# A three-hop graph layer with residual and normalisation: products with W in fp32, and the loads of x and A spread over three queues

## Chip, cores and metric

One Trainium2 chip (trn2), one core. The metric is device microseconds of the kernel, the median of several runs; lower is better. Beside that there is one profiled execution, from which all rows below come.

## What is computed

The reference, cut to what matters (x is 1354 x 128, A = adj is 1354 x 1354 with entries 0 or 1, W1 to W3 are 128 x 128, all fp32):

```python
A2 = A @ A
A3 = A2 @ A
f1 = A @ x @ W1
f2 = A2 @ x @ W2
f3 = A3 @ x @ W3
return layernorm(x + (f1 + f2 + f3) / 3.0, axis=-1, eps=1e-5)
```

## The kernel before

It never forms A2 or A3. It works from the right: v0 = x·W3, v1 = x·W2 + A·v0, v2 = x·W1 + A·v1, and the sum of the three terms is A·v2. So there are three passes over A (p = 0, 1, 2), each of 11 row tiles times 11 inner blocks of 128 x 128.

**Tiling.** The 1354 rows are split over G = 4 groups of 32 partitions (Q = 32): group g holds rows from g x 352 on, and row tile t (T = 11 of them) takes 32 rows from each group. Columns are split the same way, so a row tile of A lies in `a_nat[:, t]` as 128 partitions x 4 column groups x 352. Each group's load (`a_dmas`) fills 32 partitions with up to 4 pieces of 352 or 298 numbers a row. In the last two tiles (t >= TF = 9) the last group has only 10 rows left in all; `a_rest` loads these and a memset fills the pad.

**Precision.** A's entries are exact in fp32r. v0, v1 and v2 are split into a high part (a ScalarE copy that rounds to fp32r) and a low part (the difference, from VectorE or GpSimd), which stand side by side, so that one matmul of 256 columns multiplies a block of A with both (L545); the two halves are added afterwards (L368). x, transposed (`x_t`), and the W's (`w_pair`) are split in the same way. For v0 each row tile takes four products of 128 columns in one PSUM region (L519 to L521). For x·W2 and x·W1, which begin the sums of passes 0 and 1, `times_w` makes two products of 256 columns (L508, L509), 22 such pairs in all.

**Stages of a row tile of A.** Loads into `a_nat`; VectorE transposes 32 x 32 blocks into `a_turned` (`turn_a`, L343, two buffers); ScalarE copies to fp32r into `a_t` (`store_at`, L268); TensorE (PE) multiplies. A result tile n goes PE, VectorE's sum (`add_up`, L368), ScalarE's rounding (`high`, L301), GpSimd's difference (L257), and is then an inner block of the next pass. Semaphores count all of it.

**What sets the order.** Each engine runs a list written out by hand. PE's is `order`: pass 0 takes row tiles as they come (it waits for `at_ready`), and between two of them PE does parts of the first four tiles of pass 1 for which v1 is there, up to SPARE = 7 blocks at a time. VectorE alternates `add_up(n)` and `turn_a(n + 3)`, ScalarE `store_at(n + 2)` and `high(n)`. Behind their own work both check that A has no low words (`check_low`); if it had, a general version in fp32 would run behind the fast one. It doesn't run with these inputs.

**Queues.** SyncE issues x (4 loads), W3 and all of A (44 loads, groups in the order 0, 2, 1, 3). GpSimd's software queue carries the last rows of x, W1 and W2 and the last rows of A. The output goes out over SyncE and GpSimd.

**Opening.** PE runs WARM = 8 matmuls on zeros, then the 11 transposes of x (L503) when x, its last rows, the identity and the pad are there, then v0.

Of the kernel before, what the change touches and what calls it, by code (L numbers as in the profile page):

```python
# [28 lines left out]
def gnn_resnorm(nc: bass.Bass, x: bass.AP, adj: bass.AP, w1: bass.AP, w2: bass.AP, w3: bass.AP, out: bass.AP):  # L29
# [14 lines left out]
    with ExitStack() as ctx:  # L44
# [35 lines left out]
        g_xt = sb("g_xt", [P, 2, P], F32R)  # L80
# [183 lines left out]
        def _(act):  # L264
# [16 lines left out]
            act.wait_ge(w3_in, 16)
            nc.scalar.activation(w_pair[:, 2, 0, :], w_sb[:, 2, :], ACT.Copy).then_inc(w_high, 1)
            for i, (a, b) in enumerate(XG):
                act.wait_ge(xt_done, i + 1)
                nc.scalar.activation(x_t[:, a:b, 0, :], in_bank(xt_ps[i], b - a), ACT.Copy).then_inc(xt_high, 1)
# [40 lines left out]
        def _(dve):  # L326
            nc.vector.memset(warm[:], 0.0).then_inc(warm_ready, 1)
            nc.vector.memset(eps[:], EPS).then_inc(consts_ready, 1)
            nc.vector.memset(ones[:], 1.0).then_inc(consts_ready, 1)
# [270 lines left out]
```

## Time and profile before

| | us |
|---|---|
| median of 3 runs | 77.02 |
| lowest, highest | 76.77, 77.37 |
| the profiled execution's own time | 77.73 |
| its span, first to last instruction | 75.9 |
| PE busy in it | 66.7 |
| VectorE (DVE), ScalarE (ACT), GpSimd (POOL) busy | 51.4, 38.7, 18.2 |

In the rows, PE is a matmul, PEld its weight load, which overlaps; SPq and POOLq are the queues of instructions on SyncE and GpSimd. Matmuls are pipelined, so the time of one is longer than the distance between two: count rows of many by their number. A row of the timeline may stand for several instructions (xN). L numbers are lines of the kernel before.

### The profile page before, as it was taken

How to read it: one execution, taken by the hardware profiler on the slowest of the kernel's cores; microseconds unless marked ns; L12 is line 12 of the kernel's file. 1: busy time of each engine (PE TensorE's matmuls, PEld its weight loads, DVE VectorE, ACT ScalarE, POOL GpSimd, SP SyncE). 2: the span in 40 equal slices, each digit the busy share in tenths (PEclk: the TensorE clock that was granted, in tenths of full speed). 3: DMA queues.
4: the chain of work that ended last, by engine and by line, in shares of the span. 5: the costliest groups of instructions: out<-in, count | busy, mean ns of one | idle time of the engine just before them, and what ended most of it. 6: DMA issues, size and time to landing. Idle time of an engine off the chain costs nothing.

```text
span 75.9 us, 1359 instructions
## 1 busy us (share of the span) xinstructions
PE 66.7 (88%) x472; PEld 63.4 (84%) x472; DVE 51.4 (68%) x123; ACT 38.7 (51%) x78; POOL 18.2 (24%) x41
## 2 busy tenths in 40 slices
PE   3954999999999999999999999999999999997000
PEld 1304799999999999999999999999999999996000
DVE  2901493833738999969996539992299887877900
ACT  6101711930962888884787429998179522121300
POOL 5697000300002022222223113345520003003010
PEclk9999999999999999999999999999999999999995
DMA  0999999999999999998000000000000003104321
GB/s 8 249 232 244 222 238 242 245 245 245 245 243 246 250 241 247 248 256 189 8 13 0 0 0 0 0 0 4 9 0 0 0 0 78 25 0 106 75 58 40
DMA packets 9190, 9.02 MB, mean 119 GB/s; under 512 B 1090, under 2 KB 9118, under 8 KB 9182
## 3 DMA queue, kind: packets, MB, share of 16 engines
q1 hardware_dynamic: 8862, 8.61, 50.6%
q0 software_dynamic: 320, 0.31, 1.6%
q8 instruction: 4, 0.07, 0.4%
q14 instruction: 4, 0.03, 0.1%
HBM read 8.22 MB, written 0.69 MB: 117 GB/s over the span
## 4 chain that ended last, share of the span: by engine, by line
PE 80%; DMA 6%; issue 5%; SPq 2%; DVE 1%; POOL 1%; POOLq 1%
PE bank L545 55%; PE bank L520 13%; DMA x_sb<-in_x_dram 6%; PE bank L508 4%; PE bank L509 4%; PE bank L503 3%; SPq L213 2%; POOL out_dram L261 1%; POOLq L44 1%; DVE t_sb L400 0%; DVE y_sb L392 0%; DVE stats L412 0%; DVE moments L416 0%; PE bank L553 0%; DVE y_sb L407 0%
## 5 line engine op out<-in xcount | busy, mean ns | idle before, releaser
L545 PE MATMUL bank<-v_even,a_t 128*128 128x256 f32 x242 | 32.1, 289 | 0.0
L545 PEld LDWEIGHTS bank<-v_even,a_t 128*128 128x128 f32 x242 | 30.9, 198 | 0.0
L343 DVE STREAM_TRANSPOSE a_turned<-a_nat 128x1408 f32<-128x1408 f32 x11 | 17.9, 1631 | 0.6 <-DMA a_nat<-in_adj_dram 0.5
L268 ACT ACTIVATE a_t<-a_turned 128x1408 fp32r<-128x1408 f32 x11 | 15.2, 1379 | 5.0 <-DVE a_turned L343 5.0
L545 PE MATMUL bank<-v_odd,a_t 128*128 128x256 f32 x121 | 17.1, 283 | 0.0
L545 PEld LDWEIGHTS bank<-v_odd,a_t 128*128 128x128 f32 x121 | 15.7, 192 | 0.0
L368 DVE TENSOR_REDUCE u_sb<-bank 128x128 f32<-128x256 f32 x22 | 8.7, 409 | 7.3 <-PE bank L545 7.2
L257 POOL TENSOR_TENSOR v_odd<-u_sb,v_odd 128x128 fp32r<-128x128 f32 x11 | 5.1, 465 | 24.2 <-ACT v_odd L301 24.2
L520 PEld LDWEIGHTS bank<-w_pair,x_t 128*128 128x128 f32 x44 | 9.5, 332 | 0.4 <-issue 0.4
L520 PE MATMUL bank<-w_pair,x_t 128*128 128x128 f32 x44 | 9.6, 416 | 0.0
L275 ACT ACTIVATE low_out<-a_nat 128x704 bf16<-128x704 uint16 x12 | 9.3, 779 | 0.1
L373 DVE TENSOR_REDUCE low_sum<-a_nat 128x1 f32<-128x704 uint16 x10 | 8.6, 875 | 0.0
L313 ACT ACTIVATE std<-moments,eps 128x1 f32<-128x1 f32 x11 | 3.2, 293 | 9.1 <-DVE moments L416 9.1
L257 POOL TENSOR_TENSOR v_even<-u_sb,v_even 128x128 fp32r<-128x128 f32 x11 | 5.0, 464 | 7.3 <-ACT v_even L301 7.3
L508 PE MATMUL bank<-w_pair,x_t 128*128 128x256 f32 x22 | 6.7, 312 | 0.0
L509 PE MATMUL bank<-w_pair,x_t 128*128 128x256 f32 x22 | 6.6, 307 | 0.0
L261 POOL DMA_DIRECT2D out_dram<-y_sb x3 | 1.7, 580 | 14.4 <-DVE y_sb L392 14.4
L301 ACT ACTIVATE v_even<-u_sb 128x128 fp32r<-128x128 f32 x11 | 3.2, 305 | 4.0 <-DVE u_sb L368 3.8
L356 DVE TENSOR_TENSOR v_even<-bank,v_even 128x512 fp32r<-128x512 f32 (+1 forms) x3 | 1.9, 648 | 4.5 <-ACT v_even L288 4.5
L288 ACT ACTIVATE v_even<-bank 128x512 fp32r<-128x512 f32 (+1 forms) x3 | 1.7, 562 | 6.4 <-PE bank L520 6.4
L508 PEld LDWEIGHTS bank<-w_pair,x_t 128*128 128x128 f32 x22 | 4.8, 217 | 0.0
L509 PEld LDWEIGHTS bank<-w_pair,x_t 128*128 128x128 f32 x22 | 4.8, 217 | 0.0
(40 smaller groups left out, 46.9 us busy)
## 6 DMA issues: line engine op xcount, KB each, us to landing
a_nat<-in_adj_dram SPq DMA_DIRECT2D x27, 176.0 KB, 8.8
a_nat<-in_adj_dram SPq DMA_DIRECT2D x9, 149.0 KB, 9.7
a_nat<-in_adj_dram SPq DMA_DIRECT2D x6, 132.0 KB, 10.3
x_sb<-in_x_dram SPq DMA_DIRECT2D x3, 176.0 KB, 3.3
out_dram<-y_sb SPq DMA_DIRECT2D x5, 64.0 KB
out_dram<-y_sb SPq DMA_DIRECT2D x5, 48.0 KB
a_nat<-in_adj_dram SPq DMA_DIRECT2D x2, 111.8 KB, 10.1
x_sb<-in_x_dram SPq DMA_DIRECT2D x1, 144.0 KB, 4.3
```

What stands on the lines that cost most here:

```text
L257: nc.gpsimd.tensor_tensor(v[p + 1][:, t, 1, :], u_sb[:, n % SLOTS, :], v[p + 1][:, t, 0, :].bitcast(F32), ALU.subtract).then_inc(low_ready, 1)
L268: nc.scalar.activation(a_t[:, t, :, :], a_turned[:, t % NT, :, :], ACT.Copy).then_inc(at_ready, 1)
L275: nc.scalar.activation(low_out[:, :], low_words(i), ACT.Copy, accum_out=low_sum[:, i:i + 1]).then_inc(lowsum_act, 1)
L301: nc.scalar.activation(v[p + 1][:, t, 0, :], u_sb[:, n % SLOTS, :], ACT.Copy).then_inc(high_ready, 1)
L313: nc.scalar.activation(std[:, t:t + 1], moments[:, t, 1:2], ACT.Sqrt, bias=eps[:, :]).then_inc(std_ready, 1)
L343: nc.vector.transpose(a_turned[:, t % NT, :, :].rearrange("p s (h r) -> p h s r", r=Q), a_nat[:, t, :, :].rearrange("p h (s c) -> p h s c" ...
L368: nc.vector.tensor_reduce(u_sb[:, n % SLOTS, :], bank[bank_of(n)][:, 0:2 * F].rearrange("p (h f) -> p f h", h=2), AX.X, ALU.add).then_inc( ...
L373: nc.vector.tensor_reduce(low_sum[:, i:i + 1], low_words(i), AX.X, ALU.max).then_inc(lowsum_dve, 1)
L508: nc.tensor.matmul(ps, x_t[:, t, 0, :], w_pair[:, w, :, :].rearrange("p h f -> p (h f)"), start=True, stop=False)
L509: return nc.tensor.matmul(ps, x_t[:, t, 1, :], w_pair[:, w, :, :].rearrange("p h f -> p (h f)"), start=False, stop=stop)
L520: mm = nc.tensor.matmul(v0_ps[i][:, (t - a) * F:(t - a + 1) * F], x_t[:, t, h // 2, :], w_pair[:, 2, h % 2, :], start=(h == 0), stop=(h == 3))
L545: mm = nc.tensor.matmul(ps, a_t[:, t, s, :], v[p][:, s, :, :].rearrange("p h f -> p (h f)"), start=(p == 2 and s == 0), stop=(s == T - 1))
```

## The change

- Products with W in fp32: `x_t` is one fp32 copy, and `w_pair` is gone with its rounding, its differences and their waits. v0 takes one fp32 product of 128 columns per row tile, and so does the begin of a sum in passes 0 and 1, which fills only the first 128 columns.
- x: groups 0 and 1 from SyncE, 2 and 3 from ScalarE, which also loads W3, then groups 2 and 3 of A's row tiles 0 and 1 (EARLY = 2), then W1 and W2.
- A: groups 0 and 1 from SyncE for all tiles; groups 2 and 3 of tiles 2 to 10 from GpSimd. `turn_a` waits for both halves. `a_rest` moves to SyncE, behind tile 8.
- The memsets of the pads move from GpSimd to VectorE. WARM is 10 instead of 8.

```diff
-WARM = 8
+WARM = 10
+EARLY = 2
@@ sync
-            for dst, src in x_dmas:
+            for dst, src in x_dmas[:G // 2]:
                 sp.dma_start(dst, src).then_inc(x_in, 16)
-            sp.dma_start(w_sb[:, 2, :], w3).then_inc(w3_in, 16)
             for t in range(T):
-                tile = a_dmas(t)
-                for g in (0, 2, 1, 3):
-                    dst, src = tile[g]
+                for dst, src in a_dmas(t)[:G // 2]:
                     sp.dma_start(dst, src).then_inc(a_in[t], 16)
+                if t == TF - 1:
+                    sp.wait_ge(pads_ready, 2)
+                    for dst, src in a_rest:
+                        sp.dma_start(dst, src).then_inc(a_rest_in, 16)
@@ gpsimd
-            for i, w in enumerate((w1, w2)):
-                pool.dma_start(w_sb[:, i, :], w).then_inc(w12_in, 16)
-            for dst, src in a_rest:
-                pool.dma_start(dst, src).then_inc(a_rest_in, 16)
-            pool.wait_ge(w_high, 2)
-            pool.wait_ge(w12_in, 32)
-            nc.gpsimd.tensor_tensor(w_pair[:, 0:2, 1, :], w_sb[:, 0:2, :], w_pair[:, 0:2, 0, :].bitcast(F32),
-                                    ALU.subtract).then_inc(w12_ready, 1)
+            for t in range(EARLY, T):
+                for dst, src in a_dmas(t)[G // 2:]:
+                    pool.dma_start(dst, src).then_inc(a_right_in[t], 16)
@@ scalar
+            for dst, src in x_dmas[G // 2:]:
+                act.dma_start(dst, src).then_inc(x_in, 16)
+            act.dma_start(w_sb[:, 2, :], w3).then_inc(w3_in, 16)
+            for t in range(EARLY):
+                for dst, src in a_dmas(t)[G // 2:]:
+                    act.dma_start(dst, src).then_inc(a_in[t], 16)
+            for i, w in enumerate((w1, w2)):
+                act.dma_start(w_sb[:, i, :], w).then_inc(w12_in, 16)
@@ vector
             def turn_a(t):
-                dve.wait_ge(a_in[t], 16 * G)
+                dve.wait_ge(a_in[t], 16 * (G if t < EARLY else G // 2))
+                if t >= EARLY:
+                    dve.wait_ge(a_right_in[t], 16 * (G // 2))
@@ tensor
-                    for h in range(4):
-                        mm = nc.tensor.matmul(v0_ps[i][:, (t - a) * F:(t - a + 1) * F], x_t[:, t, h // 2, :],
-                                              w_pair[:, 2, h % 2, :], start=(h == 0), stop=(h == 3))
+                    mm = nc.tensor.matmul(v0_ps[i][:, (t - a) * F:(t - a + 1) * F], x_t[:, t, :], w_sb[:, 2, :],
+                                          start=True, stop=True)
-            pe.wait_ge(w12_ready, 1)
+            pe.wait_ge(w12_in, 32)
-                        times_w(ps, t, 1 - p, False)
+                        nc.tensor.matmul(ps[:, 0:F], x_t[:, t, :], w_sb[:, 1 - p, :], start=True, stop=False,
+                                         skip_group_check=True)
```

How the instructions stand now. On PE, the start of the program after the change: warm-up on `warm`, transposes of `x_sb`, v0 (L503, x_t with W3), the W products (L518) of tiles 0 to 3, then the first two row tiles of A (L529).

```order
2 L486 MATMUL bank<-warm 128x512 x9
3 L494 MATMUL bank<-ident,x_sb 128x128 [waits x_in,x_rest_in,pads_ready,ident_ready]
4 L494 MATMUL bank<-ident,x_sb 128x128 x10
5 L503 MATMUL bank<-w_sb,x_t 128x128 [waits xt_ready,w3_in]
6 L503 MATMUL bank<-w_sb,x_t 128x128 x3
7 L503 MATMUL bank<-w_sb,x_t 128x128 [waits xt_ready]
8 L503 MATMUL bank<-w_sb,x_t 128x128 x3
9 L503 MATMUL bank<-w_sb,x_t 128x128 [waits xt_ready]
10 L503 MATMUL bank<-w_sb,x_t 128x128 x2
11 L518 MATMUL bank<-w_sb,x_t 128x128 [waits w12_in]
12 L518 MATMUL bank<-w_sb,x_t 128x128 x3
13 L529 MATMUL bank<-v_even,a_t 128x256 [waits v0_ready,at_ready]
```

The 44 products of v0 are 11, and PE waits for the arrival of W1 and W2 themselves (`w12_in`) ahead of the first row tile of A, where it waited for GpSimd's difference (`w12_ready`).

On ScalarE, the start of its list before:

```order
1 L280 ACT_TABLE_LOAD
2 L280 ACTIVATE std<-eps 128x1 [waits consts_ready]
3 L282 ACTIVATE w_pair<-w_sb 128x128 [waits w3_in]
4 L285 ACTIVATE x_t<-bank 128x4x128 [waits xt_done] x2
5 L285 ACTIVATE x_t<-bank 128x3x128 [waits xt_done]
```

and after, where nine loads stand ahead of its table load:

```order
1 L272 DMA x_sb<-in_x_dram 32x11x128
2 L272 DMA x_sb<-in_x_dram 32x9x128
3 L273 DMA w_sb<-in_L_gnn_W_dram 128x128
4 L276 DMA a_nat<-in_adj_dram 32x4x352
5 L276 DMA a_nat<-in_adj_dram 32x4x298
6 L276 DMA a_nat<-in_adj_dram 32x4x352
7 L276 DMA a_nat<-in_adj_dram 32x4x298
8 L278 DMA w_sb<-in_L_gnn_W_dram 128x128 x2
9 L280 ACT_TABLE_LOAD
10 L280 ACTIVATE std<-eps 128x1 [waits consts_ready]
11 L283 ACTIVATE x_t<-bank 128x512 [waits xt_done] x2
```

W1 and W2 are the last two loads of ScalarE's queue, behind 1034 KB of x, W3 and A. On SyncE, after the change, the whole list of loads:

```order
L213 DMA x_sb<-in_x_dram 32x11x128 x2
L216 DMA a_nat<-in_adj_dram 32x4x352 x18
L220 DMA a_nat<-in_adj_dram 10x352 [waits pads_ready]
L220 DMA a_nat<-in_adj_dram 10x352 x2
L220 DMA a_nat<-in_adj_dram 10x298
L216 DMA a_nat<-in_adj_dram 32x3x352 x4
```

Of the 44 loads of A 22 are left here (groups 0 and 1), and the 4 small ones have come; GpSimd's list has 18 loads of A in place of W1, W2 and the 4 small ones, all ahead of its first difference.

## Rows read from the trace of the kernel before

**Rows 1.** The page: busy time, slices of the span, bytes, the chain by engine

```profile
PE 66.7 (88%) x472; PEld 63.4 (84%) x472; DVE 51.4 (68%) x123; ACT 38.7 (51%) x78; POOL 18.2 (24%) x41
...
PE   3954999999999999999999999999999999997000
...
PEclk9999999999999999999999999999999999999995
...
GB/s 8 249 232 244 222 238 242 245 245 245 245 243 246 250 241 247 248 256 189 8 13 0 0 0 0 0 0 4 9 0 0 0 0 78 25 0 106 75 58 40
...
HBM read 8.22 MB, written 0.69 MB: 117 GB/s over the span
...
PE 80%; DMA 6%; issue 5%; SPq 2%; DVE 1%; POOL 1%; POOLq 1%
```

**Rows 2.** The chain in order of time: start us, us, what

```profile
2.19 4.25 DMA x_sb<-in_x_dram
...
19.44 0.21 PE bank L508
...
24.29 0.12 PE bank L508
```

**Rows 3.** Timeline of the opening: start us, us, engine line op, out<-in xcount

```profile
0.74 1.28 ACT L280 ACT_TABLE_LOAD   x1 [0.74 <-PEq L589]
...
0.74 1.91 SPq L213 DMA_DIRECT2D x_sb<-in_x_dram  x4
...
1.20 3.59 PE L495 MATMUL bank<-warm 128*128 128x512 bf16 x8 [1.20 <-DVE warm L327]
...
3.86 1.14 POOL L247 DMA_DIRECT2D w_sb<-in_L_gnn_W_dram  x2 [0.30 <-POOL a_nat L244]
...
6.69 2.58 PE L503 MATMUL bank<-ident,x_sb 128*128 128x128 f32 x11 [1.90 <-DMA x_sb<-in_x_dram]
...
8.45 0.69 DVE L351 TENSOR_TENSOR x_t<-bank,x_t 128x512 fp32r<-128x512 f32 x1 [0.93 <-ACT x_t L285]
...
9.28 9.62 PE L520 MATMUL bank<-w_pair,x_t 128*128 128x128 f32 x44
...
23.87 0.46 POOL L257 TENSOR_TENSOR v_odd<-u_sb,v_odd 128x128 fp32r<-128x128 f32 x1 [9.18 <-ACT v_odd L301]
```

**Rows 4.** Timeline of PE at the end

```profile
65.61 4.22 PE L545 MATMUL bank<-v_even,a_t 128*128 128x256 f32 x33
```

**Rows 5.** Timeline of the last row tiles of A, VectorE, ScalarE and PE

```profile
27.09 1.62 DVE L343 STREAM_TRANSPOSE a_turned<-a_nat 128x1408 f32<-128x1408 f32 x1
...
28.95 1.62 DVE L343 STREAM_TRANSPOSE a_turned<-a_nat 128x1408 f32<-128x1408 f32 x1
...
33.44 1.65 DVE L343 STREAM_TRANSPOSE a_turned<-a_nat 128x1408 f32<-128x1408 f32 x1 [0.54 <-DMA a_nat<-in_adj_dram]
...
37.32 1.63 DVE L343 STREAM_TRANSPOSE a_turned<-a_nat 128x1408 f32<-128x1408 f32 x1
...
38.98 1.38 ACT L268 ACTIVATE a_t<-a_turned 128x1408 fp32r<-128x1408 f32 x1 [0.28 <-DVE a_turned L343]
...
41.16 1.48 PE L545 MATMUL bank<-v_even,a_t 128*128 128x256 f32 x11
```

**Rows 6.** Windows: stretch, length, busy us of each engine, PEclk, DMA share, GB/s

```profile
2.00:3.00 1.00, 1.00 (x4) 0.42 (x3) 1.00 (x1) 0.22 (x2) 0.66 (x4) 1.00 0.99 278
...
6.00:7.00 1.00, 0.31 (x2) 0.34 (x3) 0.00 (x0) 0.12 (x1) 1.00 (x3) 1.00 1.05 244
7.00:8.00 1.00, 1.00 (x7) 1.00 (x6) 0.29 (x1) 0.38 (x2) 0.07 (x1) 1.00 1.08 239
...
14.00:20.00 6.00, 6.00 (x29) 6.00 (x30) 3.07 (x5) 2.79 (x4) 0.69 (x1) 1.00 1.09 244
```

**Rows 7.** The page's DMA issues: KB each, median us from issue to landing

```profile
w_sb<-in_L_gnn_W_dram POOLq DMA_DIRECT2D x2, 64.0 KB, 4.5
...
a_nat<-in_adj_dram POOLq DMA_DIRECT2D x3, 13.8 KB, 6.2
```

More of the change, by code:

```diff
@@ L56, in gnn_resnorm @@
         x_sb = sb("x_sb", [P, T, F], F32)
-        x_t = sb("x_t", [P, T, 2, P], F32R)
+        x_t = sb("x_t", [P, T, P], F32)
         w_sb = sb("w_sb", [P, 3, F], F32)
-        w_pair = sb("w_pair", [P, 3, 2, F], F32R)
         v_even = sb("v_even", [P, T, 2, F], F32R)
@@ L79, in gnn_resnorm @@
         g_factor = [sb(f"g_factor{i}", [P, T, F], F32) for i in range(2)]
[L80 removed]
+        g_xt = sb("g_xt", [P, P], F32)
         a_stage = a_turned[:, 0, :, :]
@@ L143, in gnn_resnorm @@
             sem, ("warm_ready", "ident_ready", "pads_ready", "columns_ready", "consts_ready"))
-        x_in, x_rest_in, w3_in, w12_in, w_high, w_ready, w12_ready = map(
-            sem, ("x_in", "x_rest_in", "w3_in", "w12_in", "w_high", "w_ready", "w12_ready"))
+        x_in, x_rest_in, w3_in, w12_in = map(sem, ("x_in", "x_rest_in", "w3_in", "w12_in"))
         a_rest_in = sem("a_rest_in")
         a_in = [sem(f"a_in{t}") for t in range(T)]
-        xt_done, xt_high, xt_ready = map(sem, ("xt_done", "xt_high", "xt_ready"))
+        a_right_in = [sem(f"a_right_in{t}") for t in range(T)]
+        xt_done, xt_ready = map(sem, ("xt_done", "xt_ready"))
         v0_done, v0_high, v0_ready = map(sem, ("v0_done", "v0_high", "v0_ready"))
@@ L276, in check_low @@
                                      accum_out=low_sum[:, i:i + 1]).then_inc(lowsum_act, 1)
+            for dst, src in x_dmas[G // 2:]:
[6 more added lines that the diff above has]
+                act.dma_start(w_sb[:, i, :], w).then_inc(w12_in, 16)
             act.wait_ge(consts_ready, 1)
             nc.scalar.activation(std[:, 0:1], eps[:, :], ACT.Sqrt)
[L281 to L282 removed]
             for i, (a, b) in enumerate(XG):
                 act.wait_ge(xt_done, i + 1)
[L285 removed]
+                nc.scalar.activation(x_t[:, a:b, :], in_bank(xt_ps[i], b - a), ACT.Copy).then_inc(xt_ready, 1)
             for i, (a, b) in enumerate(XG):
@@ L327, in _ @@
             nc.vector.memset(warm[:], 0.0).then_inc(warm_ready, 1)
+            nc.vector.memset(x_sb[(G - 1) * Q:, TF:, :], 0.0).then_inc(pads_ready, 1)
             nc.vector.memset(eps[:], EPS).then_inc(consts_ready, 1)
             nc.vector.memset(ones[:], 1.0).then_inc(consts_ready, 1)
+            nc.vector.memset(a_nat[:, TF:, G - 1, :], 0.0).then_inc(pads_ready, 1)
             nc.vector.memset(a_nat[(G - 1) * Q:, 0:TF, :, TAIL:], 0.0).then_inc(columns_ready, 1)
@@ L344, in turn_a @@
                                     a_nat[:, t, :, :].rearrange("p h (s c) -> p h s c", c=Q)).then_inc(at_turned, 1)
-            dve.wait_ge(w_high, 1)
-            nc.vector.tensor_tensor(w_pair[:, 2, 1, :], w_sb[:, 2, :], w_pair[:, 2, 0, :].bitcast(F32),
-                                    ALU.subtract).then_inc(w_ready, 1)
-            for i, (a, b) in enumerate(XG):
-                dve.wait_ge(xt_high, i + 1)
-                nc.vector.tensor_tensor(x_t[:, a:b, 1, :], in_bank(xt_ps[i], b - a), x_t[:, a:b, 0, :].bitcast(F32),
-                                        ALU.subtract).then_inc(xt_ready, 1)
             turn_a(0)
@@ L462, in _ @@
                         if q < 3:
-                            nc.vector.tensor_copy(g_xt[:, :, :], x_t[:, bass.ds(t, 1), :, :].rearrange(
-                                "p o h n -> p (o h) n").bitcast(F32)).then_inc(g_x, 1)
+                            nc.vector.tensor_copy(g_xt[:, :], x_t[:, bass.ds(t, 1), :].rearrange("p o n -> p (o n)")
+                                                  ).then_inc(g_x, 1)
                         if q >= 1:
@@ L504, in _ @@
                 mm.then_inc(xt_done, 1)
-            def times_w(ps, t, w, stop):
-                nc.tensor.matmul(ps, x_t[:, t, 0, :], w_pair[:, w, :, :].rearrange("p h f -> p (h f)"), start=True, stop=False)
-                return nc.tensor.matmul(ps, x_t[:, t, 1, :], w_pair[:, w, :, :].rearrange("p h f -> p (h f)"),
-                                        start=False, stop=stop)
-            pe.wait_ge(w_ready, 1)
+            pe.wait_ge(w3_in, 16)
             for i, (a, b) in enumerate(XG):
@@ L545, in _ @@
                     mm = nc.tensor.matmul(ps, a_t[:, t, s, :], v[p][:, s, :, :].rearrange("p h f -> p (h f)"),
-                                          start=(p == 2 and s == 0), stop=(s == T - 1))
+                                          start=(p == 2 and s == 0), stop=(s == T - 1), skip_group_check=p < 2)
                 if s1 == T:
@@ L566, in _ @@
                             pe.wait_ge(g_x, m + 1)
-                            for h in range(2):
-                                mm = nc.tensor.matmul(ps[:, 0:2 * F], g_xt[:, h, :],
-                                                      w_pair[:, 2 - q, :, :].rearrange("p h f -> p (h f)"),
-                                                      start=(h == 0), stop=(q == 0 and h == 1))
+                            mm = nc.tensor.matmul(ps[:, 0:F], g_xt[:, :], w_sb[:, 2 - q, :], start=True, stop=(q == 0))
                         if q >= 1:
```

18 lines of the change are left out of this document (5 added, 13 removed).

## The prediction

> **What bounds the kernel now.** I read the page first, for who is busy when [rows 1]: TensorE (PE) is busy 66.7 us of 75.9, all nines from the fifth to the thirty-sixth slice, the chain that ended last is 80% PE and 6% DMA, and loads run at some 245 GB/s from 2 us to about 36 us. Then the chain in order of time [rows 2]: x's fourth load goes out at 2.19 and has landed 4.25 us later. Then the timeline of the opening [rows 3]: warm-up matmuls to 4.8 us, nothing until x is there at 6.69, 11 transposes in 2.58 us, 44 products x·W3 in 9.62 us; the products with A begin behind 18.9. PE is never without work again until 69.8 [rows 4]. So PE bounds the kernel, but by little. The last row tile of A (tile 10) enters VectorE's transpose at 37.32 and ScalarE's copy at 38.98, is ready 1.38 us later at 40.36, and PE takes it at 41.16 [rows 5]: 0.8 us is the slack of the load stream there. Once it was already late: the transpose at 33.44 (tile 8) had stood 0.54 us for a DMA [rows 5]. PE and the load stream are two bounds that nearly coincide.
>
> **The clock.** The page gives a granted clock of 1.00 until the last slices [rows 1], but the same 256-column product (L508) occupies the chain for 0.21 us at 19.44 and 0.12 us at 24.29 [rows 2]. 256 columns in 0.21 us are the 1.2 GHz level, 0.12 us is near the 2.4 GHz level. So the opening, transposes and 128-column products with it, ran at the lower level, whatever the page says, and the rise came some 4 us after the 256-column products had begun.
>
> **The change, products with W.** Before, a row tile of v0 takes four fp32r products of 128 columns, 9.62/44 = 0.219 us each [rows 3]: 0.875 us. After, one fp32 product, which no row shows. Lower end: like a transpose, also fp32 and 128 columns, 2.58/11 = 0.234 us. Upper end: like the four it replaces, 0.875. In between lies a matmul that streams 512 columns, four times 128: 3.59/8 = 0.45 with the last one's tail. I take 0.43. v0 then takes 11 x 0.43 = 4.7 us, 4.9 less. In the other 22, a pair at 0.24 us (upper level) becomes one product of half of 0.43, 0.215: 0.03 less each, between 0.12 less and 0.20 more.
> The Trainium skill ("FP8 and Floating Point Precision", TensorE Precision Notes) says that true FP32 takes four passes through the array. If the passes only stream, that gives the same 0.43; if each also loads its operand, it is the upper end. No row of before decides it.
>
> **x and its copies.** The x_t subtraction that goes (VectorE, 8.45 + 0.69 = 9.14) was over before the transposes were (6.69 + 2.58 = 9.27) [rows 3], so dropping it frees nothing on the path. x over two queues takes two issues of 0.48 us (1.91/4 [rows 3]) out of SyncE's row; but x is 672 KB, 2.9 us at the stream's 240 GB/s, so the issues were half hidden: I give 0.35 us and put x at 6.1. ScalarE now issues nine DMAs, 9 x 0.48, then its table load of 1.28 [rows 3], and is free at 0.74 + 4.3 + 1.5 = 6.5, ahead of the first x_t copy at about 7.2. WARM = 10 ends at 5.6, still ahead of x. v0 then runs from 8.7 to 13.4, and the W·x products could begin at 13.4 where they began at 18.9: 5.5 us earlier. Were PE the only bound, that would be the gain.
>
> **What PE runs into: the load stream.** The DMA engines are in use from about 1.8 us on (the second slice) in both kernels, and the bytes are the same, 8.22 MB read [rows 1]. At 240 GB/s they end at 36 us, whoever issues them. Does another queue raise the rate? From 6 to 8 us GpSimd's queue loads W1 and W2 beside SyncE's stream, and the sum is 244 and 239 GB/s, against 244 of SyncE's queue alone from 14 to 20 us; the engines' busy share is 1.05, 1.08 and 1.09 [rows 6]. So I keep the rate.
> The Trainium skill speaks against this change here ("SBUF — State Buffer", "Can I just issue two DMAs to hit both halves?"): two concurrent DMAs to the two halves of the partitions came to only 6% over one, since all run on the same 16 engines. By +6% the stream would end 1.9 us sooner and the gain would be about 1.5 us. The trace agrees in that the second queue added nothing in 6 to 8 us; at A's own shapes no row shows it.
>
> **Who gets the rate.** GpSimd's two loads of 64 KB took 4.5 us to land, its three of 13.8 KB even 6.2 us [rows 7]: a queue is served in turns with the others. I take equal turns. By the shapes of the loads (32x4x352 fp32 is 176 KB) SyncE's queue has 4102 KB after the change, ScalarE's 1162, GpSimd's 2768; 240 GB/s are 234 KB/us. Until GpSimd's stream sets in at 4.0, two queues take 257 KB each. Then three take 78 KB/us each: ScalarE's other 905 KB end at 15.6. W1 and W2 are the last of them, so w12_in comes near 16.6 and PE stands from 13.4 to 16.6. Then two take 117 each: GpSimd's remaining 1860 KB end at 31.5, SyncE has 3020 by then, and its half of tile 8 (up to 3520 KB) ends at 33.6 and lands near 34.6; before, tile 8 was in at 33.44. VectorE turns a tile every 1.86 us (27.09, 28.95 [rows 5]): tiles 8, 9, 10 at 34.7, 36.6, 38.5. Tile 10 is 1.2 us later than 37.32, ready at 41.55 and on PE at 41.7, against 41.16: +0.5 us. The order on PE is fixed, so what follows it, 41.16 to 69.8, is the same work less 7 W products x 0.03 = 0.2 us. **Sum: +0.5 - 0.2 = +0.3 us.** Behind PE's end nothing changes. The profiled execution took 77.73 us for its span of 75.9, 0.7 above the median; the terms are differences, so the median 77.02 becomes 77.3.
>
> **Costed at nothing.** GpSimd's 18 issues at 0.57 us (1.14/2 [rows 3]) fill 2.2 to 12.5 us; its first subtraction was wanted at 23.87, so 11 us cover them. Were its queue to fill up and the issues to block, v's low halves, which stand behind them, would be late for PE one to one. The memsets that went to VectorE end before tile 0 is in. SyncE's wait on pads_ready is met long before SyncE comes to it. The wait on a_right_in is the arrival already counted.
>
> **Rivals.** (A) The rate rises, since each engine is now offered both halves of the partitions at once, where SyncE alternated them from one load to the next. For it: the first loads, from 2 to 3 us, ran at 278 GB/s [rows 6]. Against: 6 to 8 us. At 265 GB/s the stream ends 3.2 us sooner, 3.0 at tile 8: +0.3 - 3.0 = -2.7, 74.3 us. The floor is PE's 5.5 us less its 0.2, 71.4.
> (B) Slower: the fp32 product is at its upper end, because the load of its stationary operand is repeated for each pass. For it: a 128-column fp32r product takes 0.219 us at the lower level, no less than a 256-column one, so its columns do not set it. Place: the 7 W products behind tile 10. Price: 0.44 for 0.24, 7 x 0.20 = 1.4, with the +0.5 and some lost catching up before tile 10: +2.0, 79.0. It is over 1% slower from 0.28 us a product.
> (C) Slower: the clock rises late, since PE stands from 13.4 and then waits for tiles. At the lower level a tile takes 15 x 0.21 + 0.43 = 3.6 us, more than the 2.9 in which the stream brings one. A rise at 27 us instead of 22.6 is 2.2 us of work lost, 0.7 of it in gaps that PE has anyway: +1.5 + 0.3, 78.8.
> (D) The queues are not served in equal turns but SyncE's first; tiles come as before and the slack of 0.8 is the gain, with the 0.2: 76.0.
>
> **Chances.** Forecast 0.27 (its own range 76.6 to 78.2), A 0.30, B 0.18, C 0.17, D 0.08. A measurement of this kernel tells about 1% from no change. Faster by more: A, most of D: 0.36. Within 1%: 0.24. Slower by more: B, C and the upper part of the forecast: 0.40. The range leaves out the strongest A, and B and C together: 73.2 to 80.2.
>
> **What would show it.** Right: 235 to 250 GB/s until 36 us; PE standing for W1 and W2 between 13 and 17 us; the transpose of tile 8 behind 34 us; gaps of PE before several tiles; v0's products 0.43 us apart. Wrong: over 255 GB/s and tile 10 turned before 36 us (A); v0's products over 0.8 us apart (B); 256-column products still 0.21 us apart behind 24 us (C).

## The result: 4.9% slower, and the profile after

The changed kernel takes 80.84 us (median of 4, 80.25 to 81.29), the kernel before in the same comparison 77.04 (median of 4, 76.77 to 77.37): ratio 1.049, 95% interval 1.040 to 1.057. The forecast was 77.3, its range 73.2 to 80.2. The time lies above the range. Executions over 1.5% longer than the fastest of their kernel, which most kernels have, are left out of the ratios, so a ratio below need not be that of the medians beside it.

The page of the kernel after, its lines that answer to [rows 1], and the queues (L numbers from here on are lines of the kernel that ran):

```profile
span 78.0 us, 1312 instructions
...
PE 59.8 (77%) x452; PEld 56.0 (72%) x452; DVE 50.5 (65%) x121; ACT 37.8 (49%) x76; POOL 23.0 (29%) x50
...
PE   3985950000499999999999999999999999998000
...
PEclk9999999955555899999999999999999999999997
...
GB/s 15 299 255 286 285 284 270 264 299 300 296 284 228 209 206 205 218 25 0 0 0 8 4 0 0 0 4 0 0 8 0 0 0 40 61 0 90 87 54 37
...
q1 hardware_dynamic: 5086, 4.77, 27.6%
q0 software_dynamic: 1104, 2.96, 13.4%
q10 hardware_dynamic: 1680, 1.19, 6.2%
...
PE 62%; DMA 20%; ACTq 5%; issue 4%; DVE 1%; POOL 1%; POOLq 1%
```

PE has 6.9 us less work than before (59.8 for 66.7) and a hole of zeros where before all was nines. The loads run faster, 255 to 300 GB/s up to about 24 us, then at some 207, and are done by 34 us. The chain gives 20% of the span to one DMA. q1 is SyncE's queue, q10 ScalarE's, q0 GpSimd's.

Timeline of PE after, which answers to [rows 3] and [rows 5]:

```profile
6.70 1.39 PE L494 MATMUL bank<-ident,x_sb 128*128 128x128 f32 x11 [1.17 <-DMA x_sb<-in_x_dram]
8.10 2.69 PE L503 MATMUL bank<-w_sb,x_t 128*128 128x128 f32 x22
20.52 2.08 PE L518 MATMUL bank<-w_sb,x_t 128*128 128x128 f32 x8 [9.72 <-DMA w_sb<-in_L_gnn_W_dram]
22.25 4.42 PE L529 MATMUL bank<-v_even,a_t 128*128 128x256 f32 x22
26.50 1.06 PE L518 MATMUL bank<-w_sb,x_t 128*128 128x128 f32 x8
...
43.25 1.56 PE L529 MATMUL bank<-v_even,a_t 128*128 128x256 f32 x11
```

PE has finished v0 at 10.8 us, 8 us sooner than before, and then stands 9.72 us for W1 and W2. From 20.52 on it never waits again. Each fp32 product shows as two matmul records, so x22 are the 11 products of v0, 0.244 us each. Until about 26 us PE runs at half rate: the 4 products with W behind the wait (x8) take 2.08 us, the next 4 take 1.06. The last row, at 43.25, is tile 10's first on PE, at 41.16 before: 2.09 us later, and the span is 78.0 for 75.9, 2.1 longer.

What these 2.09 us are made of shows beside the same places on PE in the kernel before: the first product with W behind v0, the first products with A, and the first with W behind them.

```profile
18.70 0.52 PE L508 MATMUL bank<-w_pair,x_t 128*128 128x256 f32 x1
...
20.52 3.77 PE L545 MATMUL bank<-v_even,a_t 128*128 128x256 f32 x22
24.12 0.28 PE L508 MATMUL bank<-w_pair,x_t 128*128 128x256 f32 x1
```

The first product with W starts at 20.52 for 18.70, 1.82 us later. The 22 products with A of row tiles 0 and 1 then take 4.25 us after (22.25 to 26.50) and 3.60 before (20.52 to 24.12), since the clock after is at its lower level for longer: 0.65. The cheaper products with W give back 0.38 on the way to tile 10.

The two profiled executions, 80.25 and 77.73 us, are 2.5 apart, the medians 3.8. The other 1.3 us no trace explains.

The start of tile 10 on PE is a ruler for all that follows. The span less that start is 34.74 us before and 34.75 after, and lay between 34.5 and 34.8 in the kernels below whose numbers are given. Whatever a version gains or loses, it does so before tile 10.

VectorE's transposes of A's tiles 0, 1, 2, 3 and 10, and the page's DMA issues (answering to [rows 5] and [rows 7]):

```profile
10.26 1.65 DVE L343 STREAM_TRANSPOSE a_turned<-a_nat 128x1408 f32<-128x1408 f32 x1 [5.38 <-DMA a_nat<-in_adj_dram]
15.97 1.65 DVE L343 STREAM_TRANSPOSE a_turned<-a_nat 128x1408 f32<-128x1408 f32 x1 [3.49 <-DMA a_nat<-in_adj_dram]
18.58 1.62 DVE L343 STREAM_TRANSPOSE a_turned<-a_nat 128x1408 f32<-128x1408 f32 x1
25.32 1.63 DVE L343 STREAM_TRANSPOSE a_turned<-a_nat 128x1408 f32<-128x1408 f32 x1
...
39.13 1.63 DVE L343 STREAM_TRANSPOSE a_turned<-a_nat 128x1408 f32<-128x1408 f32 x1
```

```profile
a_nat<-in_adj_dram SPq DMA_DIRECT2D x18, 176.0 KB, 15.6
a_nat<-in_adj_dram POOLq DMA_DIRECT2D x7, 176.0 KB, 9.8
...
w_sb<-in_L_gnn_W_dram ACTq DMA_DIRECT2D x3, 64.0 KB, 14.1
```

Windows of the kernel after, PE alone (busy, PEclk, DMA share, GB/s), to hold beside [rows 6]:

```profile
12.00:16.00 4.00, 0.00 (x0) 0.94 1.07 278
16.00:20.00 4.00, 0.00 (x0) 0.50 1.07 294
20.00:24.00 4.00, 3.48 (x16) 0.50 1.04 285
24.00:28.00 4.00, 4.00 (x30) 0.78 1.11 211
28.00:32.00 4.00, 4.00 (x36) 1.00 1.11 210
```

The granted clock falls to 0.50, the 1.2 GHz level, while PE stands, and is at 1.00 again at 26 us. From 24 us SyncE's queue is alone, and it writes only partitions 0 to 63: 210 GB/s at a busy share of 1.11, where before it wrote both halves in turn at 244 and 1.09.

Who got the rate. A count of the trace's own packet records by queue, before and after, GB/s and mean bytes of a record (the records of 4 bytes between the loads are counted too):

```
               SyncE q1      ScalarE q10    GpSimd q0
before 14-20   244 (1198 B)  -              -
after   8-14    63 (1250 B)   59 (1158 B)   154 (3106 B)
after  14-20    77 (1236 B)   29 (508 B)    183 (2914 B)
after  24-30   208 (1251 B)  -              -
```

The three queues are served in turns, but a turn is a packet and not a number of bytes. From 8 to 14 us each of the three moved 50 to 51 records a microsecond, from 14 to 20 us 56 to 63. GpSimd's packets are 2.5 times SyncE's and it gets 2.4 times the bandwidth. W1 and W2, in packets of 512 bytes behind A's on ScalarE's queue, get 29 GB/s. The Trainium skill ("DMA: Bandwidth & Descriptors", Queues, rings and completion order) says that each engine goes round the queues packet by packet. The trace agrees in these ratios; the prediction did not weigh this rule. (The page counts several descriptors to a packet, and the trace's records do not show where such a packet ends, so the ratios are all that agrees.)

### The profile page after: what moved, and what is told of

Its sections match the earlier page's. It is cut to its first block, busy times and chain, and to the rows that moved or that the text cites. A ratio compares the mean times of both kernels' runs of the same rounds, so it can differ in the third digit from the quotient of the medians.

```text
span 78.0 us, 1312 instructions
## 1 busy us (share of the span) xinstructions
PE 59.8 (77%) x452; PEld 56.0 (72%) x452; DVE 50.5 (65%) x121; ACT 37.8 (49%) x76; POOL 23.0 (29%) x50
## 3 DMA queue, kind: packets, MB, share of 16 engines
q0 software_dynamic: 1104, 2.96, 13.4%
## 4 chain that ended last, share of the span: by engine, by line
PE 62%; DMA 20%; ACTq 5%; issue 4%; DVE 1%; POOL 1%; POOLq 1%
PE bank L529 55%; DMA w_sb<-in_L_gnn_W_dram 20%; PE bank L518 8%; ACTq L276 2%; ACTq L272 1%; POOL out_dram L253 1%; POOLq L45 1%; ACTq L278 1%; ACTq L273 1%; DVE t_sb L393 0%; DVE y_sb L385 0%; DVE stats L405 0%; DVE moments L409 0%; PE bank L537 0%; DVE y_sb L400 0%
## 5 line engine op out<-in xcount | busy, mean ns | idle before, releaser
L529 PE MATMUL bank<-v_even,a_t 128*128 128x256 f32 x242 | 33.3, 295 | 0.0
L529 PEld LDWEIGHTS bank<-v_even,a_t 128*128 128x128 f32 x242 | 31.3, 201 | 0.0
L260 ACT ACTIVATE a_t<-a_turned 128x1408 fp32r<-128x1408 f32 x11 | 15.2, 1380 | 10.8 <-DVE a_turned L343 10.8
L529 PE MATMUL bank<-v_odd,a_t 128*128 128x256 f32 x121 | 17.5, 288 | 0.0
L518 PE MATMUL bank<-w_sb,x_t 128*128 128x128 f32 x44 | 8.5, 304 | 9.7 <-DMA w_sb<-in_L_gnn_W_dram 9.7
L529 PEld LDWEIGHTS bank<-v_odd,a_t 128*128 128x128 f32 x121 | 15.6, 191 | 0.0
L518 PEld LDWEIGHTS bank<-w_sb,x_t 128*128 128x128 f32 x44 | 7.1, 217 | 9.9 <-DMA w_sb<-in_L_gnn_W_dram 9.9
L245 POOL DMA_DIRECT2D a_nat<-in_adj_dram x18 | 9.8, 555 | 0.0
L297 ACT ACTIVATE v_odd<-u_sb 128x128 fp32r<-128x128 f32 x11 | 3.3, 297 | 5.7 <-DVE u_sb L361 5.7
L486 PE MATMUL bank<-warm 128*128 128x512 bf16 x10 | 4.3, 619 | 1.2 <-DVE warm L323 1.2
L393 DVE SCALAR_TENSOR_TENSOR t_sb<-bank,x_sb 128x128 f32<-128x128 f32 x11 | 3.2, 289 | 1.9 <-PE bank L529 1.9
L486 PEld LDWEIGHTS bank<-warm 128*128 128x128 bf16 x10 | 1.3, 144 | 3.4 <-issue 2.2
```

The costliest lines, as they stand in the source:

```text
L245: pool.dma_start(dst, src).then_inc(a_right_in[t], 16)
L260: nc.scalar.activation(a_t[:, t, :, :], a_turned[:, t % NT, :, :], ACT.Copy).then_inc(at_ready, 1)
L297: nc.scalar.activation(v[p + 1][:, t, 0, :], u_sb[:, n % SLOTS, :], ACT.Copy).then_inc(high_ready, 1)
L486: nc.tensor.matmul(bank[4 + i % 4][:, :], warm[:, 0:P], warm[:, :], start=True, stop=True)
L518: nc.tensor.matmul(ps[:, 0:F], x_t[:, t, :], w_sb[:, 1 - p, :], start=True, stop=False, skip_group_check=True)
L529: mm = nc.tensor.matmul(ps, a_t[:, t, s, :], v[p][:, s, :, :].rearrange("p h f -> p (h f)"), start=(p == 2 and s == 0), stop=(s == T - 1), ...
```

## Experiments

Rows with the same value of "before" ran on one chip. For e7, e12, e13 and e14 there is no ratio with an interval; their medians and ranges stand alone. All but e3, e4 and e7 have the memsets of the pads on VectorE, as the change has; no run has them alone, but in the change they end at 4.9 us, before x is in.

| run | median us (range) | before, same chip | ratio, interval | tile 10 on PE |
|---|---|---|---|---|
| e1 W early | 81.95 (80.55-82.68) | 77.80 | 1.060, 1.043-1.077 | 43.67 |
| e2 fillers | 79.47 (79.26-81.45) | 77.80 | 1.039, 1.031-1.047 | 42.77 |
| e3 products only | 76.44 (75.25-77.66) | 77.80 | 0.986, 0.976-0.996 | 41.08 |
| e4 before, WARM = 10 | 77.81 (77.05-78.50) | 77.80 | 1.015, 1.002-1.028 | 41.81 |
| e5 queues only | 81.39 (81.29-82.55) | 77.36 | 1.054, 1.041-1.067 | 44.78 |
| e6 two hardware queues | 74.38 (73.36-74.73) | 77.36 | 0.959, 0.947-0.972 | 38.20 |
| e7 before, order 0 1 2 3 | 79.39 (76.81-79.82) | 77.36 | - | 43.12 |
| e8 mixed halves | 83.39 (82.50-84.22) | 77.36 | 1.071, 1.057-1.085 | 47.07 |
| e9 GpSimd held back | 81.11 (80.18-81.58) | 77.44 | 1.054, 1.035-1.073 | 44.59 |
| e10 = e6, W on GpSimd | 70.34 (70.10-71.19) | 77.44 | 0.920, 0.911-0.929 | 34.63 |
| e11 = e10 + fillers | 70.28 (70.20-70.34) | 77.44 | 0.921, 0.916-0.925 | 33.81 |
| e12 = e10, old products | 77.95 (76.55-78.34) | 77.44 | - | 41.78 |
| e13 change, W on GpSimd | 77.76 (76.98-78.27) | 77.20 | - | 41.15 |
| e14 = e13, EARLY = 5 | 78.00 (77.63-78.71) | 77.20 | - | 41.38 |

**e1: W1 and W2 earlier.** The first theory was that the loss is their late arrival.

```diff
             act.dma_start(w_sb[:, 2, :], w3).then_inc(w3_in, 16)
+            for i, w in enumerate((w1, w2)):
+                act.dma_start(w_sb[:, i, :], w).then_inc(w12_in, 16)
             for t in range(EARLY):
```

> The changed kernel with W1 and W2 issued by ScalarE right behind W3, ahead of A's tiles 0 and 1. Theory 1 (PE's wait for W1 and W2, 10.8 to 20.5 us, and the low clock that follows it to 25.8 us are the loss): W1 and W2 land by 8 us, PE starts tile 0 when its copy is ready near 13.3 us, tile 10 reaches PE near 39 us instead of 43.25, and the time falls to 76 to 77.5 us. Rival (the late and uneven arrival of A's halves is the loss, the wait only stands where PE would wait anyway): over 79.5 us, PE gaps before tiles 2 to 6 in place of the one gap.

The wait went and the time did not. PE and VectorE in e1:

```profile
11.02 1.06 PE L518 MATMUL bank<-w_sb,x_t 128*128 128x128 f32 x8
18.39 1.22 PE L529 MATMUL bank<-v_even,a_t 128*128 128x256 f32 x4 [6.31 <-ACT a_t L260]
23.36 3.73 PE L529 MATMUL bank<-v_even,a_t 128*128 128x256 f32 x18 [3.75 <-DVE v_even L349]
...
15.28 1.65 DVE L343 STREAM_TRANSPOSE a_turned<-a_nat 128x1408 f32<-128x1408 f32 x1 [10.39 <-DMA a_nat<-in_adj_dram]
21.08 1.65 DVE L343 STREAM_TRANSPOSE a_turned<-a_nat 128x1408 f32<-128x1408 f32 x1 [3.58 <-DMA a_nat<-in_adj_dram]
```

The products with W start at 11.02, but 128 KB in small packets ahead of tiles 0 and 1, on a queue that is served packet for packet, moved those tiles from 10.26 and 15.97 to 15.28 and 21.08. PE stands 10.1 us in all, no less than the change's 9.7. The second part of it, 3.75 us, is a wait for `v_even` and not for tile 1 itself: on VectorE the subtractions that make the low halves of v0's row tiles 4 to 10 (L349) stand behind the transpose of tile 1, so that a late tile 1 also keeps PE from blocks 4 to 10 of tile 0. No run moved these subtractions ahead. "A late W1 and W2" fell as the whole cause; what stayed is the starved queue.

**e2: the clock alone.** 44 matmuls on zeros (128x512) in front of the wait for W1 and W2.

> The changed kernel with 44 matmuls on zeros of 512 columns put behind v0, where PE waits for W1 and W2; nothing else changes. They take about 9.5 us at the upper clock, the length of the wait. Theory 1a (of the loss, the low clock from 20.5 to 25.8 us is about 2.6 us): 78 to 78.7 us, matmuls of 256 columns 0.12 us apart from 21 us on. Rival (the clock is paid in waits that PE has anyway): no faster than 80.

The granted clock stayed at 1.00 through the wait (mean 0.98), and products with A took 2.87 us for 22 where the change took 4.42. PE in e2:

```profile
21.80 1.16 PE L520 MATMUL bank<-w_sb,x_t 128*128 128x128 f32 x8 [1.12 <-DMA w_sb<-in_L_gnn_W_dram]
22.71 2.87 PE L531 MATMUL bank<-v_even,a_t 128*128 128x256 f32 x22
```

From the end of the wait to tile 10 PE took 20.97 us (21.80 to 42.77) where the change took 22.73: the upper level is worth 1.76 us there. But W1 and W2 were in 1.28 us later than in the change's trace, and x 0.4 us later; no run tells why. So tile 10 came only 0.5 us sooner, and the ratio fell by one of the 4.9 per cent (1.039 for 1.049, on another chip, with intervals that overlap). 79.47 us lies between theory and rival.

**e3 and e5: the two parts of the change, each alone.** e3 is the kernel before with the fp32 products and its own queues; e5 has the change's queues (W1 and W2 early) and the products of before.

> The kernel before with the fp32 products with W alone; its queues, memsets and WARM = 8 stay. v0 then ends about 4 us sooner, but tile 10 of A still lands at 36.9 us. Theory (load stream bounds, slack 0.8 us): 76.0 to 76.6 us. Rival (PE bounds before): 72 to 74 us.

> The kernel before with the change's queues, memsets and WARM = 10, W1 and W2 early behind W3, and its fp32r products of before. Compared with e1, which differs in the products alone: if the products matter beside the queues, it is 1 us or more slower than e1; if A's stream bounds both, within 0.5 us of e1.

e3 is 1.4% faster, as expected: PE saves 5.4 us of work (61.3 for 66.7) and waits for the stream instead. In e3 the transposes at 31.17 and 33.91 stood 0.89 and 0.79 us for a DMA. (Its trace is of the longest of its executions, 77.66 us, so its tile 10 at 41.08 does not show the gain.) e5 is 5.4% slower and e1, with the new products, 6.0%. With W1 and W2 in e1's place the queues are the loss, and the products neither cause nor heal it.

**e4: is the kernel before bound by the loads?** One number: WARM = 10.

> The kernel before with WARM = 10 alone. In the changed kernel the transposes ran 0.126 us apart behind ten warm-up matmuls. If the two more raise the clock, v0's 44 products take 5.3 us instead of 9.6 and the time is again bounded by the load stream: 76.0 to 76.6 us. If not, within 0.3 us of before.

In e4 the clock was up from the start, and v0 took 5.10 us where before it took 9.62 (PE in e4):

```profile
5.93 1.51 PE L503 MATMUL bank<-ident,x_sb 128*128 128x128 f32 x11 [0.29 <-DMA x_sb<-in_x_dram]
8.18 5.10 PE L520 MATMUL bank<-w_pair,x_t 128*128 128x128 f32 x44 [0.74 <-DVE x_t L351]
```

4.5 us less in the opening and no gain (1.015, if anything slower); the transposes of tiles 0 to 8 stood 0.25 to 1.97 us each for a DMA. So the stream bounds the kernel before, as the prediction held.

**e7 and e8: halves of the partitions.** e7 is the kernel before with the groups in the order 0, 1, 2, 3, so that SyncE writes one half twice, then the other twice. e8 is e1 with groups 0, 2 on SyncE and 1, 3 on the other queues, so that each queue writes both halves in turn.

> The kernel before with A's groups issued 0, 1, 2, 3 instead of 0, 2, 1, 3. If a half of the partitions bounds the rate while only it is written, two loads in a row to one half lower the rate from 245 towards 210 GB/s and the time rises by 2 us or more. If the alternation from one load to the next does nothing, same as before.

> As e1, but SyncE loads groups 0 and 2, ScalarE and GpSimd groups 1 and 3, so that SyncE alone at the end still writes both halves. By theory 2 its rate at the end is about 240 GB/s instead of 208, and the rate beside GpSimd's stays 280 or more: A in about 1 us sooner than in e1. Rival: the rate depends on the number of queues alone, and the end runs at 205 to 210 as in the changed kernel.

Pages of e7 and of e8, GB/s:

```profile
GB/s 14 255 228 219 224 220 219 228 243 227 228 242 229 227 234 235 225 241 233 60 8 4 0 0 0 0 0 4 8 0 0 0 0 45 56 0 99 78 56 39
```

```profile
GB/s 22 287 247 255 247 231 270 249 242 248 254 245 245 242 241 240 246 28 0 0 0 0 8 4 0 0 0 4 0 0 8 0 0 0 96 0 35 128 49 44
```

e7 runs at 219 to 243 where before ran at 222 to 256; its times spread too far to call. e8 loses the 280 to 300 of two queues on different halves and is back near 245, but at the end, with SyncE alone, it keeps 241 where the change has 206. So the rate goes by which halves the requests in flight write, one half 205 to 210, both in turn 245, one queue on each 290 in the change. e8 is nevertheless the slowest of all, 83.39 us: tile 0 is turned at 16.83. The rate over the whole stream was not what the time followed.

**e6: the right halves on ScalarE's hardware queue.** GpSimd carries none of A; ScalarE issues groups 2 and 3 of all tiles, in pieces between its copies.

```diff
-            for t in range(EARLY, T):
-                for dst, src in a_dmas(t)[G // 2:]:
-                    pool.dma_start(dst, src).then_inc(a_right_in[t], 16)
@@ scalar
+            load_right(0, 2)
...
+            load_right(2, 4)
...
+                    load_right(4, 5)
                     store_at(0)
+                    load_right(5, 7)
+            load_right(7, 9)
...
+            load_right(9, 11)
```

> As e1, but ScalarE's queue, not GpSimd's, carries groups 2 and 3 of all of A's tiles, so that both queues move packets of 1408 bytes in equal turns and end together. Theory 2 (each half of the partitions takes some 208 GB/s, both together some 290, and SyncE's half alone from 23 to 34 us wastes this): about 290 GB/s to the end, A in by 30 us, 73 to 75 us. Rival (ScalarE's 22 issues of 0.48 us delay its copies by as much as the stream gains): 76 us or more.

74.38 us, 4% under the kernel before, and with a rate that I had not expected: up to 379 GB/s in slices of its page. Both queues now send packets of 1.2 KB, and tile 0 is turned at 11.04 us (15.28 in e1). No run has two hardware queues that each write both halves, so how much of the rate comes from the halves and how much from the absence of the software queue is open.

**e9: GpSimd held back.** As e1, and GpSimd waits for tiles 0 and 1 before it issues.

```diff
+            for t in range(EARLY):
+                pool.wait_ge(a_in[t], 16 * G)
             for t in range(EARLY, T):
```

> The change with W1 and W2 behind W3 on ScalarE's queue (as e1), and GpSimd told to wait until A tiles 0 and 1 have landed before it issues the right halves of tiles 2 to 10. Nothing else. Theory (the software queue's larger packets take the bandwidth that tiles 0 and 1 need first): tile 0's transpose starts by 11 us (15.3 in e1) and tile 1's by 13.5 (21.1), PE stands 3 to 5 us less, the time is 76 to 78.5 us. Rival (the loss lies in the stretch in which SyncE alone writes partitions 0 to 63 at 205 GB/s, so that the last tiles come late whatever comes first): the early tiles are earlier but the last tiles are not, and the time stays above 80.

Half right. Tiles 0 and 1 came as the theory said, at 11.00 and 13.24 us, and yet the time stayed at 81.11. VectorE and GpSimd in e9:

```profile
11.00 1.65 DVE L345 STREAM_TRANSPOSE a_turned<-a_nat 128x1408 f32<-128x1408 f32 x1 [6.12 <-DMA a_nat<-in_adj_dram]
13.24 1.65 DVE L345 STREAM_TRANSPOSE a_turned<-a_nat 128x1408 f32<-128x1408 f32 x1
23.17 1.65 DVE L345 STREAM_TRANSPOSE a_turned<-a_nat 128x1408 f32<-128x1408 f32 x1 [7.24 <-issue]
...
13.86 9.87 POOL L247 DMA_DIRECT2D a_nat<-in_adj_dram  x18 [11.37 <-DMA a_nat<-in_adj_dram]
```

GpSimd was released at 13.86, but its queue moved nothing of A until 20.1 us, 6.3 us after its first issue began (in the change its issues of A begin at 2.48 and their first packet starts at 5.67, 3.2 us later). Tile 2 was turned at 23.17, and PE stood 7.5 us for it. My expectation had priced that latency at nothing. Why it is 6.3 us here and 3.2 there no run tells.

**e10, e11, e12: the best order.** e10 is e6 with W1 and W2 on GpSimd's queue, where they go in packets of 4096 bytes, and with tiles 0 to 3 issued up front. e11 adds ten matmuls on zeros behind v0. e12 is e10 with the products of before.

> e6 (both halves on the two hardware queues, one core's SyncE and ScalarE), with W1 and W2 on GpSimd's queue and eight of ScalarE's A issues ahead of its first activation, so that four stand between the copies of x and tile 1's a_t where e6 had more. Theory: A tile 0 lands by 10.5 us (11.0 in e6), v_even no longer holds PE (1.15 us in e6), PE is the bound from 17 us on, and the time is 73.0 to 74.2 us (74.4 in e6). Rival (the software queue takes its share even for these 128 KB, or the eight issues hold up the copies of x): no better than e6, 74.4 or more.

> e10 with ten matmuls on zeros (128 x 512) on PE behind the v0 products, where PE waits for A tile 0. Theory: PE's clock stays up through the wait (low 15.6 to 22.4 us in e6), which gives back some 1 to 2 us of products that now run at half the clock: 0.7 to 1.5 us faster than e10. Rival (tile 1 and 2 arrive no earlier, so that the faster products only wait longer for them): within 0.4 us of e10.

> e10's queues with the products of the kernel before (high and low fp32r halves of x and W). Tells what the fp32 products are worth when PE and not the loads set the end. Theory: v0 takes 1.5 to 3 us longer and the copies behind it on ScalarE and VectorE hold tile 0 up, so 0.5 to 2 us slower than e10. Rival (the products lie beside the wait for tile 0 here as in the kernel before): within 0.4 us of e10.

The page of e10, and under it its timeline of PE:

```profile
GB/s 0 264 268 278 328 369 372 373 374 374 373 371 369 295 312 35 0 0 0 9 5 5 0 0 0 0 0 0 9 0 0 0 22 91 0 0 158 43 66 33
```

```profile
8.83 4.32 PE L508 MATMUL bank<-w_sb,x_t 128*128 128x128 f32 x22 [0.47 <-ACT x_t L283]
...
13.80 1.62 PE L534 MATMUL bank<-v_even,a_t 128*128 128x256 f32 x11
16.46 1.58 PE L534 MATMUL bank<-v_even,a_t 128*128 128x256 f32 x11 [1.03 <-ACT a_t L259]
...
34.63 1.56 PE L534 MATMUL bank<-v_even,a_t 128*128 128x256 f32 x11
```

70.34 us, 8% under the kernel before; I had expected 73.0 to 74.2. All of A is in by about 27 us, PE stands 1.03 us in all behind v0, and tile 10 is on PE 6.5 us before its time in the kernel before. Tile 0 is turned at 9.33, 1.7 us sooner than in e6, and tile 1 finds its issues and copies in time. e11 changes nothing that can be measured (0.921 for 0.920). In the profiled executions its tile 10 comes 0.8 us sooner, but that one of e10 had a mean clock of 0.958 where three of its others had 0.984 to 0.993: those show it up nearly throughout without fillers.

e12 takes 77.95 us with the same queues, and even its fastest execution, 76.55, is 6.2 us above e10's median. PE's transposes and v0 took 2.58 and 9.62 us there, the times of before [rows 3], and nothing waits behind 9.7 us. Its first product with A:

```profile
20.94 3.96 PE L560 MATMUL bank<-v_even,a_t 128*128 128x256 f32 x22
```

From the first transpose to that product e12 takes 13.9 us (7.08 to 20.94) and e10 6.8 (6.97 to 13.80), and tile 10 is 7.15 us apart. Most of it is the clock and not the number of products: e12's opening ran at the lower level, and the same products at the upper level took 8.2 us in e4 (5.93 to 14.12). With e4's opening e12 would be some 1.5 us behind e10, an estimate from these rows. So the products and the clock together are worth 6.2 to 7.6 us where the stream no longer binds; what the products are worth alone, at one clock, this pair does not show.

**e13 and e14: the change with one edit.** e1 had burdened the queue of tiles 0 and 1. e13 moves W1 and W2 to the head of GpSimd's queue; e14 also sets EARLY = 5.

```diff
+            for i, w in enumerate((w1, w2)):
+                pool.dma_start(w_sb[:, i, :], w).then_inc(w12_in, 16)
             for t in range(EARLY, T):
...
-            for i, w in enumerate((w1, w2)):
-                act.dma_start(w_sb[:, i, :], w).then_inc(w12_in, 16)
```

> The change with one edit: W1 and W2 are the first loads of GpSimd's software queue (in large packets, as in the kernel before) and not the last of ScalarE's. In e1 they were moved ahead of tiles 0 and 1 on ScalarE's own queue, in 512-byte packets, and held those tiles up. Theory (packets take turns, and what stands in small packets beside the software queue's large ones is starved): W1 and W2 land by 8 us, tile 0 is transposed by 11 us and tile 1 by 16.5, PE stands some 5 to 6 us in all where the change's stood 9.7, and its clock still drops: 77.5 to 79.5 us, 1.5 to 3 under the change's 80.8. Rival (three queues at once cost the time whoever carries what; PE only finds another wait, as in e1): 80.5 or more.

> e13 with EARLY = 5: ScalarE's hardware queue carries groups 2 and 3 of tiles 0 to 4, GpSimd's those of 5 to 10. Theory: tile 0 and 1 are not helped, since GpSimd's packets, of tiles wanted still later, crowd them as before; tiles 2 to 4 now come only after them on ScalarE's starved queue and PE waits there too: within 1 us of e13 or up to 2 us slower. Rival (what counts is how much the software queue carries, so that moving 1 MB off it helps): 1.5 us or more faster than e13.

PE in e13:

```profile
12.06 1.06 PE L518 MATMUL bank<-w_sb,x_t 128*128 128x128 f32 x8
12.87 0.72 PE L529 MATMUL bank<-v_even,a_t 128*128 128x256 f32 x4
17.25 3.69 PE L529 MATMUL bank<-v_even,a_t 128*128 128x256 f32 x18 [3.66 <-DVE v_even L349]
...
24.17 1.58 PE L529 MATMUL bank<-v_even,a_t 128*128 128x256 f32 x11 [0.68 <-ACT a_t L262]
...
28.13 1.57 PE L529 MATMUL bank<-v_even,a_t 128*128 128x256 f32 x11 [1.56 <-ACT a_t L262]
```

77.76 us, inside what was expected, and 3.1 us under the change: by these medians the place of two 64 KB loads was most of the loss. (The change ran on another chip; the two ranges do not meet. Beside e13 the kernel before spread from 74.80 to 77.52, six of seven executions above 76.7, so how far e13 still is from it cannot be said.) VectorE in e13:

```profile
14.97 1.65 DVE L343 STREAM_TRANSPOSE a_turned<-a_nat 128x1408 f32<-128x1408 f32 x1 [2.95 <-DMA a_nat<-in_adj_dram]
16.54 1.12 DVE L349 TENSOR_TENSOR v_even<-bank,v_even 128x512 fp32r<-128x512 f32 x2
...
21.06 1.65 DVE L343 STREAM_TRANSPOSE a_turned<-a_nat 128x1408 f32<-128x1408 f32 x1 [1.48 <-DMA a_nat<-in_adj_dram]
```

Tiles 0 and 1 are turned at 9.48 and 14.97 us, and PE's 3.66 us are again the wait for v0's low halves behind the transpose of tile 1. What is left besides are waits for tiles 3, 4 and 5. The trace's landing events tell which half of them is late. Their left halves, SyncE's, landed at 21.03, 25.00 and 27.90, the right ones, GpSimd's, at 13.95, 15.74 and 17.38. So the large packets brought their half 7 to 11 us before SyncE's small ones brought the other: SyncE's queue was starved too, and not only ScalarE's.

e14 came out the same (78.00), as the theory had it: a megabyte less on GpSimd's queue (three tiles of 176 + 149 KB) did not help, and tile 2, now on ScalarE's queue, was turned at 21.69 for 17.58.

## Why the prediction was wrong

- **The step that failed: "I take equal turns."** Equal turns of equal bytes gave each of three queues 78 KB/us and w12_in at 16.6. Served by packets, ScalarE's queue got 59 GB/s and then 29, and W1 and W2 were in at 20.5. The mechanism, PE standing for W1 and W2, was named, and its size was wrong: 9.7 us for the 3.2 of the prediction's text, where it cost nothing, since tile 8 was to bind behind it. Of the 2.09 us by which tile 10 is late in the trace, 1.82 are this late start. e13 shows its worth: with that load alone moved the time is 3.1 us less. That this comes near the forecast (77.76 for 77.3) is luck: PE stands in e13 for v0's low halves, which the text did not have, and for the left halves of tiles 3 to 5, where it had tile 8.
- **v0 was mis-sized.** The text took 0.43 us a product and v0's end at 13.4; measured were 0.244 and 10.8. So of the 6.5 us by which the text had the wait too short, 3.9 are W1 and W2 and 2.6 this; the 2.6 cost nothing, since PE only reached the same wait sooner. A product costs 0.22 where it begins a sum, as predicted (0.215). The 0.43 was a price at the lower clock, and right there: the four at 0.50, from 20.52 to 22.25, are 0.43 apart. But the clock had risen before the transposes (11 in 1.39 us for 2.58), which the text did not consider. With WARM = 10 the transposes took 1.39 to 1.51 us in seven of thirteen traces, 1.94 in one and 2.58 in five; with WARM = 8 they took 2.58 in all three. So ten warm-ups often raise it in time, and not always. B, an fp32 product at 0.875, fell.
- **Rival C came with it, from a longer wait.** The clock was at 0.50 from 15.5 to 25.75 us. Against the kernel before, which has its own low stretch, that cost 0.65 us in the trace; against a clock that stays up, 1.76 us (e2), of which e2's time shows about 1%. The 1.5 us of the text, reckoned against the kernel before, were too much.
- **"So I keep the rate" failed too, the other way.** It rose to 290 GB/s, as rival A had it and for A's reason (e8, with both halves on each queue, was back near 245), and to 374 in e10. In the change the gain went nowhere: the right halves of late tiles ran ahead (tile 3's landed at 12.2 us, its left half at 22.3), and SyncE alone brought the rest at 207. The stream ended at 34.3 us for the text's 36, and tile 8 landed at 31.7 for its 34.6. Nor did it bind: from 20.52 on PE waited for nothing. The +0.5 by way of tile 8 was the wrong term; in its place stand the wait for W1 and W2 and the clock behind it, and tile 10 was 2.1 us late. The Trainium skill's 6% for two DMAs on two halves ("SBUF — State Buffer", Can I just issue two DMAs to hit both halves?) is not what these shapes show: 245 GB/s for one queue that alternates, 369 to 374 for two hardware queues (e10).
- **What held:** the load stream bounds the kernel before (e4), so that the 5 us that PE saves do not show; and the slack of 0.8 us with the 0.2 of the W products is near what the products alone gain (e3: 1.4%, some 1.1 us, by the times; its trace does not show it).

## What to carry to other kernels

When loads are spread over queues, give each queue what is wanted first and count its share in packets, not in bytes or in queues. A queue of small packets beside one of large packets starves, and the first tiles must not stand on it. Find one late instruction behind which the time is constant, and measure every version by when it starts. Look also at what stands behind a wait on an engine that works through its list in order: here v0's low halves stood behind the transpose of a late tile. A part that gains 1% while another resource binds (the fp32 products) can be worth more once that resource is mended (by medians e10 is 7.6 us under e12, most of it by way of the clock in the opening); test parts in pairs before one is thrown away.

## What the runs showed of the hardware

- Two hardware queues, each writing its own half of the partitions, moved 369 to 374 GB/s for some 14 us (e10) and up to 379 (e6); one that alternates halves 245, one on a single half 205 to 210, the software queue beside hardware ones 255 to 300 (the change).
- An fp32 product of 128x128 by 128 columns leaves two matmul records and takes 0.244 us at the upper clock level, about as much as two fp32r products of 128 columns there (2 x 0.116, e4), and 0.43 at the lower, as much as two at the lower (2 x 0.219).
- GpSimd's queue, used again in mid-kernel, moved its first packet 6.3 us after the first issue began (e9); in the opening of the change it was 3.2.
- Three queues that carry work at once move about the same number of records a microsecond each (50 to 51 in the change from 8 to 14 us, 56 to 63 from 14 to 20), whatever their size.
